# A top-k graph layer: the groups of tanh(x W) spread singly over the first block's tiles

**Trace summary.** One profiled execution on the slowest core, in us unless ns is written; L12 is line 12 of the kernel. 1 busy time (PEld: TensorE's weight loads), 2 busy tenths in 40 slices (PEclk: granted clock), 3 DMA queues, 4 the chain that ended last, 5 costly groups with the idle time before them and its releaser, 6 DMA issues.

```text
span 926.7 us, 6358 instructions
## 1 busy us (share of the span) xinstructions
PE 914.3 (99%) x2467; PEld 435.7 (47%) x2467; DVE 844.5 (91%) x452; ACT 816.8 (88%) x334; POOL 186.5 (20%) x84
## 2 busy tenths in 40 slices
PE   7999999999999999999999999999999999999997
PEld 4555444444444444444444444444444444456555
DVE  6899899999999999999999899979999899997955
ACT  5889989989898999979899799997989889996971
POOL 0000000083001900046000640007300091001901
PEclk9999999999999999999999999999999999999999
DMA  9999968889987898878988788887988879877500
GB/s 348 417 422 429 409 264 341 304 302 338 321 308 284 311 333 320 303 274 331 335 296 316 284 317 331 317 287 284 333 328 306 319 274 335 322 296 281 195 23 25
DMA packets 39890, 281.73 MB, mean 304 GB/s; under 512 B 2865, under 2 KB 19505, under 8 KB 24113
## 3 DMA queue, kind: packets, MB, share of 16 engines
q1 hardware_dynamic: 31360, 276.77, 79.7%
q10 hardware_dynamic: 8496, 4.52, 1.6%
HBM read 277.09 MB, written 4.19 MB: 304 GB/s over the span
## 4 chain that ended last, share of the span: by engine, by line
PE 94%; DMA 2%; SPq 1%; DVE 1%; ACT 1%; issue 0%; POOL 0%; POOLq 0%; DVEq 0%
PE accT L767 80%; PE accT L776 10%; DMA ring<-adj_tiles 2%; PE turned L810 1%; PE last_acc L776 1%; SPq L268 1%; SPq L265 1%; DVE marks L522 0%; ACT ring L373 0%; ACT ring L371 0%; PE turned L742 0%; PE accT L742 0%; PE turned L828 0%; POOL rstd L346 0%; PE counts L803 0%
## 5 line engine op out<-in xcount | busy, mean ns | idle before, releaser
L767 PE MATMUL accT<-ring,hid 128*128 128x512 f32 x1792 | 773.7, 593 | 1.4 <-ACT hid L362 1.4
L767 PEld LDWEIGHTS accT<-ring,hid 128*128 128x128 f32 x1792 | 339.6, 190 | 422.7 <-issue 420.9
L389 ACT ACTIVATE ring<-ring 128x4096 f32<-128x4096 f32 x123 | 441.3, 3615 | 6.2 <-DVE ring L485 3.5
L385 ACT ACTIVATE ring<-ring 128x4096 f32<-128x4096 f32 x86 | 310.5, 3611 | 68.1 <-DVE ring L503 64.9
L522 DVE SCALAR_TENSOR_TENSOR pair_mark<-ring 128x4096 bf16<-128x4096 f32 x60 | 265.2, 4420 | 34.9 <-issue 24.9
L503 DVE TENSOR_SCALAR ring<-ring 128x4096 f32<-128x4096 f32 x86 | 194.0, 2285 | 2.0 <-DMA ring<-adj_tiles 2.0
L485 DVE SCALAR_TENSOR_TENSOR ring<-ring 128x4096 f32<-128x4096 f32 (+1 forms) x49 | 177.6, 3637 | 7.8 <-DMA ring<-adj_tiles 7.5
L255 POOL TENSOR_TENSOR neg_mean<-moments,pool_const 128x8 f32<-128x8 f32 x7 | 15.1, 2156 | 693.8 <-DVE moments L563 693.8
L529 DVE TENSOR_TENSOR marks<-marks,pair_mark 128x4096 bf16<-128x4096 bf16 x60 | 137.5, 2292 | 2.0
L776 PE MATMUL accT<-ring,hid 128*128 128x512 f32 (+1 forms) x256 | 104.9, 540 | 0.0
L776 PEld LDWEIGHTS accT<-ring,hid 128*128 128x128 f32 x256 | 44.7, 191 | 34.5 <-issue 31.3
(11 more groups left out here) (59 smaller groups left out, 196.6 us busy)
## 6 DMA issues: line engine op xcount, KB each, us to landing
ring<-adj_tiles SPq DMA_DIRECT2D x123, 2048.0 KB, 7.9
ring<-adj_tiles SPq DMA_DIRECT2D x20, 512.0 KB, 13.3
x_sb<-x SPq DMA_DIRECT2D x8, 512.0 KB, 8.9
hid<-xT_tiles SPq DMA_DIRECT2D x15, 256.0 KB, 15.2
out<-norm_sb ACTq DMA_DIRECT2D x7, 512.0 KB, 8.9
hid<-xT_tiles ACTq DMA_DIRECT2D x1, 256.0 KB, 3.4
out<-norm_sb ACTq DMA_DIRECT2D x1, 256.0 KB, 2.3
out<-norm_sb ACTq DMA_DIRECT2D x1, 192.0 KB, 2.1
```

The lines of the kernel that those rows point to most:

```text
L385: nc.scalar.activation(ring[:, t % R, :, :], ring[:, t % R, :, :], ACT.Square).then_inc(act_squared, 1)
L389: nc.scalar.activation(ring[:, t % R, :, :], ring[:, t % R, :, :], ACT.Tanh).then_inc(filtered, 1)
L767: last = nc.tensor.matmul(accT[:, parity, a, :], hid[:, t, c * D:(c + 1) * D], ring[:, t % R, c, a * BANK:(a + 1) * BANK], start=(t == 0 a ...
```

**Starting point.**

- time, median of 3: 929.43 us (929.21 to 930.63)
- profiled execution: 928.47 us, span 926.7 us
- TensorE matmul (PE) busy: 914.3 us, 99% of the span
- VectorE (DVE) busy: 844.5 us, 91%
- ScalarE (ACT) busy: 816.8 us, 88%
- chain that ended last: PE 94%, DMA 2%
- granted TensorE clock: 0.998
- DMA from 20 to 30 us: 402 GB/s

**Task.**

```
filt    = tanh(adj * adj) * (adj > 0)            # adj 8192 x 8192
new_adj = filt, the 350 largest of each row kept
h2      = tanh(x @ W_proj + b_proj)              # x 8192 x 128
feat    = relu(new_adj @ (h2 @ W_gcn) + b_gcn)
out     = layernorm(x + feat)
```

**Modification.** From tile 2 on, the products of groups come one behind each tile (tiles 0 to 11; the last two behind tile 12) instead of two behind each of tiles 2 to 7. Bias and tanh of groups 5 to 13 stand behind the tile one later than the group's number, so group 5 stands behind tile 6. The loads of x are spread likewise.

```diff
         HIDDEN_FIRST = (0, 1)
-        HIDDEN_AFTER = {0: (2,), 1: (3,), 2: (4, 5), 3: (6, 7), 4: (8, 9), 5: (10, 11), 6: (12, 13), 7: (14, 15)}
-
-        FINISHED_BEHIND = {1: (2,), 3: (3,), 4: (4, 5), 6: (6, 7), 7: (8, 9), 8: (10, 11), 9: (12, 13), 10: (14, 15)}
+        HIDDEN_AFTER = {t: (t + 2,) for t in range(12)} | {12: (14, 15)}
+
+        FINISHED_BEHIND = {1: (2,), 3: (3,), 4: (4,)} | {t: (t - 1,) for t in range(6, 15)} | {15: (14, 15)}
 
         AMID_FIRST_TILE = {0: 0, 2: 1}
 
-        XT_AHEAD = {1: (2,), 2: (3,), 3: (4, 5), 4: (6, 7), 5: (8, 9), 6: (10, 11), 7: (12, 13), 8: (14, 15)}
+        XT_AHEAD = {t: (t + 1,) for t in range(1, NT - 1)}
```

**After the run.** New time over old: 1.0167, so slower.

| | before | changed |
|---|---|---|
| time, median of 4 runs each | 929.85 us (929.21 to 930.63) | 945.57 us (943.27 to 946.21) |
| span of the profiled execution | 926.7 us | 943.5 us |

The profiled executions took 928.47 and 945.25 us. The ratio is 1.0167 with a 95% interval of 1.0155 to 1.0179: slower by 15.7 us. The forecast of slower held; the time lies outside the range of 937 to 943 us.

What follows compares the result with a forecast made beforehand. The prediction took TensorE to bound the kernel: -0.6 + 1.8 + 6.5 + 1.8 + 1.7 = +11.2 us on 929.4 gave 940.6 us, 8 in 10 between 937 and 943.

Steps and rivals of the forecast that it cites:

- start of tile 4: TensorE, block 0: tile 4 may start 0.6 us earlier, near 44.3, with one x load fewer ahead of tile 3's chunks.
- two group products more behind that start: TensorE, block 0: ten group products instead of eight stand behind tile 4's start, at 0.89 us each: +1.8 us.
- idle before tile 5: TensorE, free at about 52.2, waits for group 5, ready behind tile 6 on ScalarE at about 58.7: +6.5 us.
- idle before tile 9: TensorE, free at 89.8, waits for tile 10's group 9 on ScalarE until near 91.6: +1.8 us.
- idle before tiles 13 and 14: TensorE, block 0: two waits like that at group 9, near tiles 13 and 14, give +1.7 us.
- TensorE sets the end: After 44.89 us the chain of waits stays on TensorE; whatever idles it inside block 0 is added to the time.
- VectorE's wait for a product: Group 8's bias waits for TensorE to do tile 6, near 74.3; tile 10 reaches ScalarE near 83.8; TensorE waits 1.8 us.
- a tile always takes TensorE 6.87 us: TensorE after tile 5's wait: each tile counted at 6.87 us plus 0.89 for a group, about 7.8 us.
- one load of x fewer ahead of tile 3: Loads before tile 3's chunks: 256 KB less at about 0.4 MB/us, so tile 4 may start 0.6 us earlier.

**Why the direction was right and the size too small.**

The main cause: ScalarE does the tanh of the group that TensorE needs for tile 5 only after tile 6, and in the same way that of tile 9's group only after tile 10. TensorE, which sets the end of this kernel, idles for them, 6.46 and 1.95 us, and runs at half clock for a while afterwards. With the tanh of each group from 4 on moved behind its own tile (group q behind tile q), and nothing else of the change undone, the kernel took 930.92 us, against 945.57 changed and 929.56 before (the median of the 13 runs of that session).

In the profiled executions TensorE's first product in block 1 with W_gcn, the epilogue's, ran at 175.91 us before and at 192.65 after. These 16.74 us can be laid out from the two timelines of TensorE. They are 1.0 us more than the 15.7 between the medians, as the profiled execution of the kernel before (928.47 us) lies below its median. A restart is a tile that begins after an idle time:

| term | forecast | measured |
|---|---|---|
| start of tile 4 (44.89 before, 44.47 after) | -0.6 | -0.42 |
| two group products more behind that start | +1.8 | +1.78 |
| idle before tile 5 | +6.5 | +6.46 |
| idle before tile 9 | +1.8 | +1.95 |
| idle before tiles 13 and 14 (1.05 + 0.54) | +1.7 | +1.59 |
| four restarts, each 7.13 us in place of the pitch of 6.87 | none | +1.04 |
| half clock, tiles 5 and 9 (9.75 - 7.13, 8.83 - 7.13) | none | +4.32 |
| sum | +11.2 | +16.72 |

- That TensorE sets the end and takes every idle microsecond of block 0 into the time: right. The epilogue's product in block 1 and the last such one, at 846.92 us before, both moved by 16.74 us.
- That group 5, finished behind tile 6, idles TensorE for 6.5 us before tile 5: right, 6.46. In the changed kernel ScalarE's square of tile 6 started at 51.12, with tile 6's tanh and then the group's behind it, the latter at 58.29; TensorE was free from 52.49. The Trainium skill, "TensorE: Matmul & The Clock Gate", section "Architectural detail: the array is 16× 32×32, not 1× 128×128", says that ScalarE and VectorE are strict first-in, first-out; this trace agrees, as tile 6's 7.2 us were all done before the 0.6 us that TensorE waited for.
- That VectorE's wait for a product makes a second idle time at tile 9, and two small ones at 13 and 14: right, 3.54 us in place of 3.5; for the 1.7 us at tiles 13 and 14 the forecast gives no working, so their good size (1.59) says little. VectorE waited for TensorE's product of group 8 until 77.39 us; its marks of a pair, their addition and the clamp of tile 10 came behind, and tile 10 reached ScalarE at 86.98, with tile 9's group queued behind it. For the most part such waits of VectorE are a consequence of TensorE's lateness: with ScalarE's tanh moved and VectorE's order kept, they fell from 22.5 to 9.5 us and TensorE's idle times at tiles 5, 9, 13 and 14 were gone.
- That a tile always takes TensorE 6.87 us, idle time before it or not: this is the step that failed. The sum had 6.5 us of idle time before tile 5 and nothing for what follows it, nor for what follows the idle times before tiles 9, 13 and 14. Tiles 5 and 9 took 9.75 and 8.83 us, with the granted clock at 0.50 as each began. With the two gaps filled by nine extra matmuls the clock stayed at 1.00, both tiles took 7.13 us and the kernel took 941.77 us, inside the range of 937 to 943. So the clock's cost is 3.8 us between the medians and 4.3 us in the profiled execution; the restarts add 1.0 us. The restart's price stood in a row that the forecast used: tile 4 of the kernel before took 7.13 us, the tiles behind it 6.87.
- The two levels of the clock, 0.50 and 1.00, fit the Trainium skill, "TensorE: Matmul & The Clock Gate", section "What's actually happening": the default state is throttled, activity releases the throttle, and the two levels are 1.2 and 2.4 GHz. The trace agrees: the granted clock fell to 0.50 while TensorE idled and came back while tile 5 ran (0.50 from 63 to 64 us, 0.94 from 64 to 66), and a matmul instruction took 1061 ns at 0.50 and 592 ns at 1.00.
- That one load of x fewer ahead of tile 3 starts tile 4 0.6 us earlier: it started 0.42 us earlier, but this is not shown to be the load's doing. In two other kernels with the new loads and all work ahead of tile 4 as changed, it started at 44.66 and 44.85 us, against 44.47 in the changed kernel and 44.89 before. With the old loads put back in the changed kernel tile 4 started at 45.64 us and the kernel took 946.1 us, 0.5 us more between the medians, which is less than the runs spread.

What remains with the tanh moved is 1.36 us between the medians, with a 95% interval of about 0.4 to 2.1 us, and 1.72 us at the epilogue's product in block 1 (177.63 against 175.91). The first two terms, -0.42 + 1.78, lie within that; that they give 1.36 to the last digit is chance.

**What to carry to other kernels.**

Where an engine takes its work in order, look at what stands ahead of a small operation that the bounding engine waits for: here 7.2 us of a tile that was not yet needed stood ahead of 0.6 us that was. When a forecast has TensorE idle for some microseconds, add what comes after the idle time. A slow first tile in the same trace can be a warning. Here the kernel before had one, tile 0, which took 8.23 us where the next took 7.03:

```profile
9.25 8.23 PE L767 MATMUL accT<-ring,hid 128*128 128x512 f32 x16 [0.23 <-ACT hid L362]
```

The column of the granted clock reads 1.00 there, so that the clock was the cause at that place is not shown. When a second engine shows many new waits, ask first whether they follow from the lateness of the first: moving one operation on ScalarE told it here.

**What the runs showed that was not expected.**

The half clock came behind an idle time of only 1.95 us too (before tile 9, where it cost 1.70 us), and not behind one of 1.94 us in the changed kernel with the old loads of x put back, nor behind 1.37 and 1.05 us. Behind idle times of 6.46 and 6.50 us it cost 2.62 and 1.97 us (tiles of 9.75 and 9.10 against 7.13). So the cost of nearly the same idle time differs between two executions. What decides it, no run here was made to tell. The changed kernel's times spread over 2.9 us (943.27 to 946.21), those with the gaps filled over 1.6 us. The fastest run of the changed kernel had the highest mean granted clock (0.996) and the slowest the lowest (0.992); that fits a cost of the clock that differs from run to run, but four runs are too few to show it.
